# Splitting the operand stacks of a decoder layer by part over two DMA queues, with idle TensorE matmuls early on

**Profiler page.** The page is one execution under the profiler, slowest core; times in us unless marked ns, Lnnn a source line. Parts: engine busy times, 40 slices in busy tenths (PEclk is TensorE's granted clock), DMA queues, the critical chain, the costliest instruction groups (busy, mean ns, idle before and its releaser), DMA issues.

```text
span 355.3 us, 10461 instructions; the slowest of 8 cores (350.8 to 355.3 us)
## 1 busy us (share of the span) xinstructions
PE 324.3 (91%) x3716; PEld 261.9 (74%) x3716; DVE 270.7 (76%) x617; ACT 191.5 (54%) x457; POOL 240.1 (68%) x455
## 2 busy tenths in 40 slices
PE   1578699689999999999999999999999999999893
PEld 1566488468788888788887778888887877778672
DVE  5899546648866888799688889868797978876674
ACT  2522367716774865475747655745657555455330
POOL 3584458838885877787757777868867856756321
PEclk9965869969999999999999999999999999999999
DMA  6689865563556325615445133635201422200000
GB/s 169 222 213 208 192 152 155 144 179 111 155 158 167 81 82 145 184 29 134 137 126 161 48 108 106 166 100 152 68 17 49 112 54 62 60 17 3 18 16 30
DMA packets 48541, 39.89 MB, mean 112 GB/s; under 512 B 6889, under 2 KB 45929, under 8 KB 48489
## 3 DMA queue, kind: packets, MB, share of 16 engines
q1 hardware_dynamic: 48489, 39.21, 41.1%
HBM read 11.67 MB, written 2.10 MB: 39 GB/s over the span
## 4 chain that ended last, share of the span: by engine, by line
PE 70%; SPq 12%; issue 6%; DMA 5%; DVE 3%; POOL 2%; ACT 2%; POOLq 0%; ACTq 0%; DVEq 0%
PE bank_l L689 11%; SPq L461 8%; PE bank_t L610 8%; PE bank_s L578 8%; PE bank_o L624 7%; PE bank_l L708 6%; PE bank_o L633 4%; PE bank_l L544 4%; PE bank_s L652 4%; PE bank_s L589 4%; PE bank_l L652 3%; PE bank_l L557 3%; PE bank_x L640 2%; SPq L469 2%; DMA stack_k<-part_k 2%
## 5 line engine op out<-in xcount | busy, mean ns | idle before, releaser
L903 DVE TENSOR_REDUCE negmax<-bank_s 128x4 f32<-128x512 f32 x128 | 86.0, 684 | 28.1 <-PE bank_s L589 27.3
L822 ACT ACTIVATE probs<-bank_t 128x512 f32<-128x512 f32 x128 | 75.0, 597 | 30.4 <-PE bank_t L610 17.5
L1088 POOL TENSOR_SCALAR_AFFINE_SELECT probs<-probs 128x512 f32<-128x512 f32 x64 | 41.8, 662 | 8.5 <-ACT probs L822 8.2
L624 PE MATMUL bank_o<-probs,val 128*32 128x128 f32 x1024 | 41.6, 279 | 0.1
L544 PE MATMUL bank_l<-xT_hl,wqkv_hl 128*128 128x256 f32 x192 | 32.9, 321 | 9.1 <-DVE wqkv_hl L882 7.3
L1093 POOL TENSOR_SCALAR_AFFINE_SELECT probs<-probs 128x256 f32<-128x256 f32 x64 | 28.7, 449 | 11.8 <-ACT probs L822 11.2
L544 PEld LDWEIGHTS bank_l<-xT_hl,wqkv_hl 128*128 128x128 f32 x192 | 28.3, 219 | 10.5 <-issue 10.1
L708 PE MATMUL bank_l<-wo_sb,hid 128*128 128x256 f32 x128 | 31.4, 388 | 0.7 <-ACT hid L870 0.7
L1112 POOL TENSOR_TENSOR rstd<-vareps,mhalf 128x1 f32<-128x1 f32 x48 | 28.1, 585 | 4.0
L624 PEld LDWEIGHTS bank_o<-probs,val 128*32 128x32 f32 x1024 | 24.8, 110 | 4.2 <-issue 2.0
L578 PE MATMUL bank_s<-stack_ctx,stack_x 99*128 99x128 bf16 x256 | 24.9, 222 | 3.3 <-issue 2.8
(11 more groups left out here) (99 smaller groups left out, 758.4 us busy)
## 6 DMA issues: line engine op xcount, KB each, us to landing
stack_q<-part_q SPq DMA_DIRECT2D x48, 128.0 KB, 2.5
stack_k<-part_k SPq DMA_DIRECT2D x48, 128.0 KB, 2.5
stack_ctx<-part_ctx SPq DMA_DIRECT2D x48, 128.0 KB, 2.4
stack_x<-part_x SPq DMA_DIRECT2D x96, 64.0 KB, 2.1
xT_sb<-in_xT SPq DMA_DIRECT2D x8, 256.0 KB, 3.0
ctxT_sb<-in_ctxT SPq DMA_DIRECT2D x8, 256.0 KB, 2.8
xtok_sb<-in_x SPq DMA_DIRECT2D x8, 256.0 KB, 3.1
ctxtok_sb<-in_ctx_tok SPq DMA_DIRECT2D x8, 256.0 KB, 3.3
```

What stands on the lines that cost most here:

```text
L624: mm = pe.matmul(bank_o[VW * a:VW * a + VW, u * P:(u + 1) * P], val[:, k % 4, HPU * u + a, :], probs[:, u, a, :], start=True, stop=True, t ...
L822: act.activation(probs[:, u].rearrange("p a n -> p (a n)"), bank_t[u % 2][:], ACT.Exp, scale=SCALE).then_inc(exped[i], 1)
L903: dve.tensor_reduce(negmax[i][:, HPU * u:HPU * (u + 1)], bank_s[u % 2][:].rearrange("p (a n) -> p a n", a=HPU), AX_X, ALU.max, negate=True ...
L1088: pool.affine_select(out=pr, in_=pr, compare_op=ALU.is_ge, fill=0.0, base=0, pattern=[[0, HPU], [-1, P]], channel_multiplier=1).then_inc(m ...
```

**Old kernel.**

| measure | value |
| --- | --- |
| time, median of 3 runs | 357.36 us (356.73 to 357.82) |
| the profiled execution: its own time, its span | 357.07 us, 355.3 us |
| spans of the 8 cores in it | 350.8 to 355.3 us |
| TensorE busy | 324.3 us, 91% |
| VectorE, GpSimd, ScalarE busy | 270.7, 240.1, 191.5 us |
| chain that ended last: TensorE, SyncE's queue, issue, DMA | 70%, 12%, 6%, 5% |
| DMA moved | 39.89 MB, mean 112 GB/s |
| stack of q, of k, of ctx | 48 DMAs each, 128.0 KB, median 2.5, 2.5, 2.4 us to land |

**Reference program.**

```python
x = layernorm(x + self_attention(x))          # keys j >= i only
x = layernorm(x + cross_attention(x, ctx))    # only |i - j| <= 64; q = x, k = v = ctx
x = layernorm(x + experts(x))                 # gate: 2 best of 8 experts of 64 hidden columns, silu(u) * v
```

**Patch.**

- The six DMAs of a stack become three steps, one for each part: three DMAs of part 0, two of part 1, one of part 2 (for the q kind and the k kind of stack alike), each step waiting for its part alone. The steps of k's stack are issued from ScalarE's queue, the rest stays with SyncE.
- The marks are loaded by a DMA of their own near the start, and copied into the stacks in halves (one ring slot at a time).
- GpSimd clears a tile, `idle_b`, and 18 steps "warm" multiply it by itself, two 128x512 matmuls of bf16 each, into `bank_o`, before its first use: twelve steps ahead of the first projection, six at turns 27 to 60.
- All five plans are written anew; the DMAs at the start come in the order ctx, marks, x, weights.

```diff
@@ SYNC_PLAN
-    ("load_xT",): (0, 7, 37, 105, 276, 434, 658, 952),
-    ("load_qkv_weights",): (1,),
-    ("load_ctxT",): (2, 54, 122, 430, 785, 918, 1242, 1521),
...
-    ("stack_qk",): (26, 39, 70, 83, 187, 215, 287, 350, 497, 560, 726, 789, 1014, 1097, 1375, 1406),
...
+    ("load_ctxT",): (0, 53, 143, 544, 835, 1021, 1238, 1553),
+    ("load_marks",): (1,),
+    ("load_xT",): (2, 9, 47, 131, 283, 380, 674, 1159),
+    ("load_qkv_weights",): (3,),
+    ("load_constants", 3): (10,),
+    ("stack_q", 0): (26, 96, 189, 301, 506, 865, 1110, 1400),
+    ("stack_q", 1): (35, 107, 208, 317, 523, 874, 1166, 1412),
+    ("stack_q", 2): (38, 115, 214, 370, 532, 882, 1173, 1497),
...
@@ TENSOR_PLAN
+    ("warm",): (10.10, 10.17, 10.23, 10.30, 10.37, 10.43, 10.50, 10.57, 10.63, 10.70, 10.77, 10.83, 27.10, 27.50, 42.10, 42.50, 55.10, 60.10),
+    ("project_qk", 0): (11, 15, 28, 51, 81, 132, 193, 226, 363, 393, 530, 584, 906, 932, 1261, 1316),
...
@@ SCALAR_PLAN
+    ("stack_k", 0): (30, 69, 204, 326, 517, 784, 1129, 1411),
...
+    ("stack_k", 1): (41, 101, 215, 376, 534, 901, 1179, 1482),
+    ("stack_k", 2): (46, 123, 231, 384, 607, 913, 1199, 1505),
...
@@ VECTOR_PLAN
-    ("split_qkv_weights", 0): (6,),
...
-    ("set_marks", 0): (18,),
...
+    ("set_marks", 0, 0): (4,),
+    ("split_qkv_weights", 0): (8,),
+    ("split_qkv_weights", 1): (12,),
+    ("set_marks", 1, 0): (14,),
+    ("ctx_rest",): (17, 116, 253, 706, 879, 1100, 1366, 1757),
+    ("qk_rest", 0): (20, 29, 60, 83, 141, 163, 247, 277, 403, 450, 570, 650, 934, 962, 1314, 1387),
...
+    ("set_marks", 0, 1): (33,),
+    ("set_marks", 1, 1): (36,),
...
@@ -243,7 +259,7 @@
     NB = x.shape[0]
     NG = NB // 2
     assert NB % 4 == 0
-    CONSTANTS = (4, 3, 4, 3)
+    CONSTANTS = (3, 3, 4, 3)
 
     with ExitStack() as ctx:
         def sb(name, shape, dt=F32):
@@ -286,6 +302,7 @@
 
         stack = {n: sb(f"stack_{n}", [KS + 2, 2, HEADS, 2 * P], BF16) for n in ("q", "k", "ctx")}
         stack["x1"] = sb("stack_x1", [KS + 2, 4, HEADS, P], BF16)
+        idle_b = sb("idle_b", [P, 4 * P], BF16)
         marks = sb("marks", [KS + 2, 4, P], BF16)
 
         def stacked_rows(name, rows, k, h):
@@ -353,7 +370,9 @@
         val2_set = sem("val2_set")
         mhalf_set = sem("mhalf_set")
         bout_ready = sem("bout_ready")
+        marks_in = sem("marks_in")
         marks_set = sem("marks_set")
+        idle_set = sem("idle_set")
 
         xT_in = sem("xT_in")
         xtok_in = [sem(f"xtok_in{i}") for i in range(2)]
@@ -420,6 +439,25 @@
         y_psum = sem("y_psum")
         GATE_STEPS = 5
 
+        def terms_of(parts, part_no):
+            return [c for c in range(TERMS) if parts[c] == part_no]
+
+        def stack_pair(engine, name, p, parts, part_no):
+
+            for c in terms_of(parts, part_no):
+                dst = stack[name][term_rows(c), p % 2].rearrange("p (a t) n -> p a t n", t=2)
+                engine.dma_start(dst, part[name][:, part_no]).then_inc(stacked[name][p % 2], 16)
+
+        def stack_q_or_k(engine, k, part_no):
+
+            name, p = "qk"[k % 2], k // 2
+            wait(engine, scoresT[0], UNITS * (2 * p - 2))
+            if part_no == 0:
+                engine.wait_ge(qk_head, k + 1)
+            else:
+                engine.wait_ge((part2, part3)[part_no - 1][name], p + 1)
+            stack_pair(engine, name, p, (Q_PARTS, K_PARTS)[k % 2], part_no)
+
         block = ctx.enter_context(nc.Block())
 
         @block.sync
@@ -432,11 +470,14 @@
                     sp.dma_start(wqkv_in[:, :, n * D:(n + 1) * D], wqkv[:, :, n * D:(n + 1) * D])\
                         .then_inc(wqkv_loaded[n], 16)
 
+            def load_marks():
+                sp.dma_start(marks[TERMS * HD:], mask_rows.rearrange("i s r n -> r (i s) n")[:, :, 0:P])\
+                    .then_inc(marks_in, 16)
+
             def load_constants(n):
 
                 loads = (
-                    [(marks[TERMS * HD:], mask_rows.rearrange("i s r n -> r (i s) n")[:, :, 0:P]),
-                     (ident_b[:], ident_bf), (mask_sb[:], masks), (ident_f[:], ident)],
+                    [(ident_b[:], ident_bf), (mask_sb[:], masks), (ident_f[:], ident)],
                     [(bv_col[:], b_v), (wout_sb[:], w_out.rearrange("(k p) n -> p k n", p=P)),
                      (bout_sb[:], b_out.partition_broadcast(P))],
                     [(wproj_sb[:], w_proj.rearrange("(k p) n -> p k n", p=P)),
@@ -450,23 +491,19 @@
                 for dst, src in loads:
                     sp.dma_start(dst, src).then_inc(consts_in[n], 16)
 
-            def stack_pair(i, name, p, parts):
-
-
-                ring = p % 2
-                wait(sp, scoresT[i], UNITS * (2 * p - 2))
-                sp.wait_ge(part3[name], p + 1)
-                for c in range(TERMS):
-                    dst = stack[name][term_rows(c), ring].rearrange("p (a t) n -> p a t n", t=2)
-                    sp.dma_start(dst, part[name][:, parts[c]]).then_inc(stacked[name][ring], 16)
-
-            def stack_x1(k):
+            def stack_ctx(p, part_no):
+
+                wait(sp, scoresT[1], UNITS * (2 * p - 2))
+                sp.wait_ge((part1, part2, part3)[part_no]["ctx"], p + 1)
+                stack_pair(sp, "ctx", p, K_PARTS, part_no)
+
+            def stack_x1(k, part_no):
 
                 wait(sp, scoresT[1], UNITS * (k - 3))
-                sp.wait_ge(part3["x1"], k + 1)
-                for c in range(TERMS):
+                sp.wait_ge((part1, part2, part3)[part_no]["x1"], k + 1)
+                for c in terms_of(Q_PARTS, part_no):
                     dst = stack["x1"][term_rows(c), k % 4].rearrange("p (a t) n -> p a t n", t=2)
-                    sp.dma_start(dst, part["x1"][:, Q_PARTS[c], k % 2]).then_inc(stacked["x1"][k % 2], 16)
+                    sp.dma_start(dst, part["x1"][:, part_no, k % 2]).then_inc(stacked["x1"][k % 2], 16)
 
             def stack_maxima(i, name, k):
 
@@ -482,6 +519,8 @@
                     sp.dma_start(xT_sb[:], xT[p]).then_inc(xT_in, 16)
                 elif step == "load_qkv_weights":
                     load_qkv_weights()
+                elif step == "load_marks":
+                    load_marks()
                 elif step == "load_constants":
                     load_constants(*which)
                 elif step == "load_x":
@@ -495,12 +534,12 @@
                     wait(sp, val2_ready, 2 * p - 2)
                     sp.dma_start(ctxtok_sb[:, ring], ctx_tok[2 * p:2 * p + 2].rearrange("b s d -> s b d"))\
                         .then_inc(ctxtok_in[ring], 16)
-                elif step == "stack_qk":
-                    stack_pair(0, "qk"[k % 2], p, (Q_PARTS, K_PARTS)[k % 2])
+                elif step == "stack_q":
+                    stack_q_or_k(sp, 2 * p, which[0])
                 elif step == "stack_ctx":
-                    stack_pair(1, "ctx", p, K_PARTS)
+                    stack_ctx(p, which[0])
                 elif step == "stack_x1":
-                    stack_x1(k)
+                    stack_x1(k, which[0])
                 elif step == "stack_max1":
                     stack_maxima(0, "q", k)
                 elif step == "stack_max2":
@@ -520,6 +559,12 @@
             def take(bank):
                 if bank in reader:
                     pe.wait_ge(*reader[bank])
+
+            def warm():
+
+                pe.wait_ge(idle_set, 1)
+                for _ in range(2):
+                    pe.matmul(bank_o[:], idle_b[:, 0:P], idle_b[:], start=True, stop=True)
 
             def value_bias():
 
@@ -564,8 +609,8 @@
                 q, kk = STACKS[i]
                 ring = k // 2 % 2
                 if u == 0:
-                    if k == 0:
-                        pe.wait_ge(marks_set, 2 * i + 2)
+                    if k in (0, 2):
+                        pe.wait_ge(marks_set, 4 * i + 2 + k)
                     if i == 0:
                         pe.wait_ge(stacked["q"][ring], 16 * TERMS * (k // 4 + 1))
                     else:
@@ -711,7 +756,9 @@
                 reader["l0"] = summed[2], k + 1
 
             for (step, *which), k in timetable(TENSOR_PLAN, NB):
-                if step == "value_bias":
+                if step == "warm":
+                    warm()
+                elif step == "value_bias":
                     value_bias()
                 elif step == "project_qk":
                     project_qk(k, *which)
@@ -778,6 +825,8 @@
                         op = act.activation(part[name][:, 0, t, :], bank_l[b][:, t * 2 * P:(t + 1) * 2 * P],
                                             ACT.Identity, bias=bqk_sb[:, n:n + 1])
                     op.then_inc(qk_head, 1)
+                elif step == "stack_k":
+                    stack_q_or_k(act, 2 * p + 1, which[0])
                 elif step == "v_out":
                     if k == 0:
                         act.wait_ge(val1_set, 2)
@@ -886,13 +935,14 @@
                 dve.wait_ge(bias_psum, 1)
```

(107 more changed lines are left out.)

215 lines of the change are left out of this document (64 added, 151 removed), and 10 rows, old and new, of tables (SCALAR_PLAN, SYNC_PLAN).

**Estimate beforehand.** The first 89 us were taken as bound by SyncE's one-by-one stack DMA issue and TensorE's slow clock. 357.4 us less 4 us for earlier stacks and 3 us for clock gave 350.4 us, between 343 and 357.

**Effect.** New time over old: 0.9878, so faster.

The changed kernel takes 352.73 us, against 357.36 us before: a ratio of 0.9878, 95% interval 0.9847 to 0.9909, 4.6 us or 1.2% faster. One of its five executions took 390.06 us, with four cores at a mean clock of 0.81; such executions, of any kernel here, are left out of comparisons. In the profiled execution the slowest core's span is 352.6 us (355.3 us before), and the spans of the eight cores run from 344.4 to 352.6 us. The slowest core is core 0 here and was core 1 before, so single rows are compared with care, and the sums with medians over all eight cores.

A forecast was written before the change was run, and what follows sets the result against it.

The forecast's parts named there:

- Second pair's stacks 4 us earlier: Before 45 us: issuing parts when ready, from two queues, lands the second pair's stacks 4 us earlier than 44.2 us.
- Clock, 3 us: TensorE's slow stretches at 45 and 71 us: full clock would save 2.7 and 3.2 us; half counted, 3 us.
- The idle matmuls pay for themselves: Ahead of the first projection: 24 idle matmuls take 5.5 to 12 us, 7.33 us formerly idle; the quicker projection repays that.
- TensorE without a gap from 89 us on: From about 89 us: TensorE busy 88.11 of 89 us at full clock, so time saved earlier comes off the end.
- The way to the other side: On ScalarE, k's 48 issues (28 us) delay exponentials; idle matmuls delay first projection 4 us; about 361 us, chance 0.14.

**Why the prediction was right in its direction and too large in its size.**

The forecast was 350.4 us, between 343 and 357; measured were 352.73 us. The kernel became 4.6 us faster where 7 us were forecast.

**The main cause.** TensorE's own matmuls took less time, and this reached the end of the kernel only with the idle matmuls and the rest of the change together. Over the eight cores the median time of real matmuls fell from 321.1 to 315.2 us, while idle time and idle matmuls together rose from 32.0 to 34.3 us (316.3 and 33.3 us if moments shared with an idle matmul count as real). Four times show that neither half does it: before 357.36 us; idle matmuls alone added, 1.0014 of before; all else of the change without them, 1.0047; both, 0.9878. All else without the idle matmuls has 319.1 us of real matmuls, so they account for 2.8 to 3.9 us of the 4.8 to 5.9 us. Two places of that are seen, both of the clock: the first 24 projection matmuls took 4.5 to 5.5 us on the eight cores without idle matmuls and 3.0 to 3.2 us with them, and from 100 to 145 us the clock was 0.90 to 0.96 on seven of the eight cores without them and 1.00 on all with them. What shortened the matmuls by the other 2 us was not found. In the old order the idle matmuls shortened the real ones by 2.8 to 4.0 us (321.1 to 318.3 or 317.1), and nearly all of that came back as idle matmuls and waits.

**Second pair's stacks 4 us earlier: wrong.** The prediction took it that issuing parts early from two queues would bring the second pair's scores 4 us forward. As medians over the eight cores they began at 42.2 us in place of 42.7 us, and the first pair's at 25.1 us in place of 27.0 us; on the slowest cores, at 44.78 us in place of 44.31 us and at 27.20 us in place of 26.59 us. The prediction had named the limit, DMA engines 0.97 busy before, and then did not let it take the whole term: after, they were overfull from 18 to 27 us (a busy share of 1.14; transfers overlap in this figure), and the last DMA of the first k stack took 8.00 us from issue to landing. It also left out what hangs on that landing. ScalarE writes the second pair's parts into the buffers that the first pair's DMAs read, so it now waited for them (2.0 to 5.0 us for q, 0.9 to 2.6 us for k on the eight cores), and the last part of the second pair's k was ready at 36.9 us in place of 33.6 us (medians). The time saved in SyncE's queue was lost there.

**Clock, 3 us: the clock did pay, but not in the places named.** The term was worked out from the slowest core's stretches at 45 and at 71 us. At 45 to 54 us the clock fell, from 0.70 to 0.62 on the slowest cores and from 0.77 to 0.66 as the median of eight. At 71 to 89 us it rose from 0.81 to 1.00 on the slowest cores, but five of the eight had 1.00 there before already, and a new slow stretch at 62 to 71 us has 0.81. The clock paid where the prediction had called its gain mostly hidden behind DMAs, before 44 us: the first 24 projection matmuls took 2.96 us in place of 5.46 us on the slowest cores. So a sum of 7 us whose larger term gave 0.5 us and whose other term named the wrong stretches came within 2.4 us of the measured gain partly by luck.

**The idle matmuls pay for themselves: right, and too modest.** The first 24 idle matmuls took 7.73 us, within the 5.5 to 12 us forecast. They did not hold up the first projection, which began at 9.36 us with them and at 9.31 us without, since its weights came later in the new order of loads. With the twelve early steps alone the kernel took 353.03 us, as with all 18; with none 359.63 us. Their worth doesn't show at once. TensorE transposes the maxima of the scores 32 times, in the same order in both kernels; up to the 10th of these transposes (101 us) the median core is at the same time with and without. It shows between the 10th and the 14th (101 to 142 us), where without them TensorE stood for 1.83 us at once (slowest core) and then worked at half clock for most of 7 us. That the pause comes from a q stack landing late behind ScalarE's copy is read from the trace; why that DMA lands later without idle matmuls 80 us earlier wasn't found. That the later six alone gave 355.01 us, with slow first projections (4.5 to 5.5 us) and a clock of 1.00 from 100 to 145 us on all cores, speaks for a matter of timing there as much as for the first projections.

**TensorE without a gap from 89 us on: nearly.** On the slowest cores it was busy 86.25 of the 89 us from 89 us on in the changed kernel, 88.11 before. So what the first 89 us give up comes off the end only while no new wait arises behind them; without the idle matmuls one did, at 101 to 142 us.

**The way to the other side: real, but not taken.** The prediction's danger was k's 48 issues on ScalarE holding up the exponentials. With the new code on the old turn numbers just that happened: five issues in a row held ScalarE for 4.42 us, TensorE waited 15.4 us for exponentials, and the kernel took 378.65 us. With the new turn numbers no wait for exponentials stands among TensorE's large ones. The reverse holds as well: the new order with stacks issued whole took 394.41 us, and with whole stacks, one queue and no idle matmuls 401.54 us. With the parts kept and k's issue put back into SyncE's queue, two executions took 358.91 and 361.43 us, so the second queue is worth some 6 to 9 us in the new order.

The Trainium skill's page "TensorE: Matmul & The Clock Gate", section "Part 1: The HAM clock gate", says that the default state is throttled and that activity releases the throttle. The trace agrees: the matmuls behind 24 idle ones ran at 2.96 us for 24, those behind an idle TensorE at 5.46 us.

**What to carry to other kernels.**

Where every engine runs a fixed order, code and order are one change: the idle matmuls alone gave 1.00 of the time before, the new code with them on the old order 1.05, the new order with whole stacks from one queue 1.12, and all together 0.99. Before crediting a second DMA queue with its issue time, look at how full the DMA engines are in that stretch, and at what waits for the landing: here a DMA share of 1.14 went with a landing of 8.00 us, and the next pair's parts, which need the same buffers, came 3.3 us later. Idle matmuls on an engine that waits anyway can buy clock for the work behind them, but sum up real matmuls and the rest separately: the clock gained in one place may come back as waiting in another. And read the clock of a stretch on all cores before pricing it: the slowest core's 0.81 was 1.00 on five of the eight.

**What the runs showed of the hardware that was not expected.**

- A pause of TensorE of 1.83 us was followed by about 7 us at half clock, 107.71 to 115 us, on core 0 of the kernel without idle matmuls. On core 4 of the same run a longer pause of 2.66 us was not. So the length of a single pause doesn't decide it.
- In the kernel before, the granted clock reads 1.00 up to 16 us, while the 24 projection matmuls there took 5.46 us, against 2.96 us behind the idle matmuls. At the very start the duration of matmuls tells the clock, not that column.
- In the run of the new code with the old turn numbers, five stack DMAs issued from ScalarE in a row held its queue 4.42 us, growing from 0.57 to 1.23 us each. Over all 48 the median issue from ScalarE took 0.61 us there and 0.62 us in the changed kernel, against 0.58 us in SyncE's queue before. So an issue costs about the same from either queue, and what it costs is the compute that stands behind it.
